# Attention followed by experts on one core: TensorE sums two key tiles of the last unit, the small work of attention is placed anew, and gathered tokens go in 15 tiles of 512 and 4 of 256

**Profile.** The page is one execution under the profiler, slowest core; times in us unless marked ns, Lnnn a source line. Parts: engine busy times, 40 slices in busy tenths (PEclk is TensorE's granted clock), DMA queues, the critical chain, the costliest instruction groups (busy, mean ns, idle before and its releaser), DMA issues. The chain is left out here.

```text
span 2350.9 us, 31432 instructions
## 1 busy us (share of the span) xinstructions
PE 2203.5 (94%) x11224; PEld 1630.4 (69%) x11224; DVE 1271.5 (54%) x2215; ACT 1002.3 (43%) x1617; POOL 1543.8 (66%) x1115
## 2 busy tenths in 40 slices
PE   4799999999999999999964999999999999999997
PEld 3456556655666555666533888888788888888886
DVE  5567777778777777777724555543233323332322
ACT  2255555555555555555432222223334343434331
POOL 3288777887788778878873122116876777777672
PEclk8699999999999999999985999999999999999999
DMA  7444443653446434454105122114354444444432
GB/s 223 99 118 119 119 104 92 169 134 98 110 120 159 122 92 123 121 144 110 41 7 200 41 42 63 46 28 170 118 143 123 146 119 144 121 141 121 141 88 27
DMA packets 254795, 261.54 MB, mean 111 GB/s; under 512 B 121264, under 2 KB 213168, under 8 KB 247344
## 3 DMA queue, kind: packets, MB, share of 16 engines
q1 hardware_dynamic: 228496, 167.17, 26.7%
q0 software_dynamic: 25376, 92.17, 13.9%
q10 hardware_dynamic: 768, 0.20, 0.0%
HBM read 169.43 MB, written 89.84 MB: 110 GB/s over the span
## 5 line engine op out<-in xcount | busy, mean ns | idle before, releaser
L603 POOL TENSOR_TENSOR psum_acc<-psum_acc,PT 128x512 f32<-128x512 f32 x576 | 731.2, 1302 | 42.3 <-ACT PT L666 41.3
L666 ACT ACTIVATE PT<-bank 128x512 f32<-128x512 f32 x768 | 453.5, 599 | 485.5 <-PE bank L925 471.1
L785 DVE TENSOR_REDUCE nm<-bank 128x1 f32<-128x512 f32 x768 | 518.6, 686 | 197.9 <-PE bank L901 191.9
L1472 DVE TENSOR_TENSOR bank<-bank,gated 128x512 f32<-128x512 f32 x156 | 109.2, 700 | 565.8 <-PE bank L1505 565.6
L1505 PE MATMUL bank<-hT_hi,ws_hi 128*128 128x512 f32 x936 | 370.8, 396 | 22.5 <-POOL ws_lo L1161 17.5
L1161 POOL TENSOR_TENSOR ws_lo<-raw,ws_hi 128x2304 fp32r<-128x2304 f32 x57 | 304.0, 5346 | 121.9 <-ACT ws_hi L1256 121.6
L1505 PE MATMUL bank<-hT_lo,ws_hi 128*128 128x512 f32 x936 | 371.6, 397 | 0.0
L1505 PE MATMUL bank<-hT_hi,ws_lo 128*128 128x512 f32 x936 | 371.4, 397 | 0.0
L901 PE MATMUL bank<-K,Q 128*128 128x512 f32 x768 | 332.1, 441 | 12.5 <-DVE nm L785 8.5
L924 PE MATMUL bank<-Q,K 128*128 128x512 f32 x768 | 318.2, 414 | 2.5 <-ACT PT L666 2.4
L925 PE MATMUL bank<-Q,K 128*128 128x512 f32 x768 | 302.8, 394 | 0.0
(11 more groups left out here) (181 smaller groups left out, 3071.6 us busy)
## 6 DMA issues: line engine op xcount, KB each, us to landing
g_rows<-g_flat SPq DMA_DIRECT2D x192, 128.0 KB, 3.9
Q<-q_rows SPq DMA_DIRECT2D x72, 256.0 KB, 3.8
K<-k_rows SPq DMA_DIRECT2D x72, 256.0 KB, 5.2
k_rows<-staging SPq DMA_DIRECT2D x24, 512.0 KB, 3.2
q_rows<-staging SPq DMA_DIRECT2D x24, 512.0 KB, 3.1
g_skewed<-g_rows SPq DMA_DIRECT2D x192, 64.0 KB, 2.4
out<-ring SPq DMA_DIRECT2D x9, 768.0 KB, 3.8
w_hi<-w_split SPq DMA_DIRECT2D x33, 192.0 KB, 3.3
```

The source lines that it names most:

```text
L603: nc.gpsimd.tensor_tensor(psum_acc[:, j, :], slot(s[1] - 1) if kt == 1 else psum_acc[:, j, :], slot(s[1]), ALU.add).then_inc(sum_done, 1)
L666: nc.scalar.activation(PT[:, n % PT_BUFS, :], st_ps[n % ST_BANKS][:, :], ACT.Exp).then_inc(exp_done, 1)
L785: nc.vector.tensor_reduce(nm[:, i % 2, i // 2:i // 2 + 1], mx_ps[i % 2][:, :], AX.X, ALU.max, negate=True).then_inc(mx_done, 1)
L1472: nc.vector.tensor_tensor(u_ps[K % 2][:, :], u_ps[K % 2][:, :], gated[:, K % 2, :], ALU.mult).then_inc(hid_done, 1)
```

**Starting point.**

- time, median of 3 runs: 2351.99 us (2350.94 to 2353.99)
- profiled execution: 2352.72 us
- its span on the core: 2350.9 us
- TensorE matmul busy: 2203.5 us (94%)
- VectorE busy: 1271.5 us (54%)
- ScalarE busy: 1002.3 us (43%)
- GpSimd busy: 1543.8 us (66%)
- longest wait of TensorE for the sums of GpSimd (line 944, denominators; last unit): 10.5 us
- attention stage, about: 0 to 1243 us
- expert stage, about: 1243 us to the end

**Task.**

```python
x = x + conv_ref(ln_c(x), ...)           # x: (4, 32, 32, 384)
#   q, k, v: 12 heads of 32; attn = softmax(q k / sqrt(32) + rel_bias_h + rel_bias_w); out = (attn v) Wp + bp
t = tokens(x)                            # (4, 1024, 384)
t = t + ffn_ref(ln_t(t), ...)

def ffn_ref(x, ...):                     # inner width 768, E, K = 3, 2
    shared_out = (silu(x @ shared_gate) * (x @ shared_up)) @ shared_down
    probs = sigmoid(x @ router_w + routing_bias)
    scores, indices = top_k(probs, 2); scores = scores / scores.sum(-1)
    combine_w = (one_hot(indices, 3) * scores[..., None]).sum(-2)
    out_e = the same network with the weights of each of the 3 routed experts
    return shared_out + einsum("ebsh,bse->bsh", out_e, combine_w)
```

**Change tried.** Three things. First, in the last attention unit GpSimd sums six key tiles instead of eight, and TensorE adds the last two itself while it forms the denominators. Second, the slot numbers of attention's small work are others. Third, gathered tokens go in 15 tiles of 512 (`FULL`) and 4 of 256 (`SHORT`); lists are counted in pieces of 256, and the map on VectorE gives pairs of pieces to full tiles and the rest to short ones. In a short tile all work by token (products, activations, gathers, writes) has half its width or count; the weights are the same as for a full tile. The low part of piece 0 is made by VectorE for the shared expert, and for the last three short tiles, in two halves, so that the semaphore `ws_ready` becomes one for each piece, and GpSimd takes the pieces in the order 1, 0, 2 there. The waits count tiles of 128 tokens instead of whole tiles.

```diff
--- before.py
+++ after.py
@@ -41,25 +41,25 @@
 PT_BUFS = 10
 TILES = HG * QT
 QUADS = TT // 4
-SUMMED = 8
+SUMMED, SUMMED_LAST = 8, 6
 A, B = 0, 1
 G_COLS = 2 * P + SIDE
 G_ROW = 2 * G_COLS
 
 BT_AT, DEN_AT = (-4, -1), 2
-MAX_AT = (0, 1, 2, 2, 3, 4, 5, 6, 8, 8, 9, 10, 11, 12, 12, 14, 15, 15, 16, 16, 17, 19, 20, 21, 22, 22, 23, 23, 24, 25, 26, 26)
-NM_AT = (15, 28)
+MAX_AT = (0, 1, 2, 2, 3, 4, 5, 6, 8, 8, 9, 10, 11, 12, 12, 14, 15, 15, 16, 17, 17, 19, 19, 21, 21, 22, 23, 23, 24, 25, 26, 26)
+NM_AT = (18, 28)
 RECS = 2
-REC_AT, EVAC_AT, HIGH_AT, LOW_AT = (4, 5), 7, 12, 11
-Q_AT = (6, 7)
+REC_AT, EVAC_AT, HIGH_AT, LOW_AT = (4, 5), 7, 11, 12
+Q_AT = (6, 8)
 G_AT = ((9, 12), (11, 13))
-GIN_AT = (20, 22)
-PROJ_AT = ((19, 23, 26, 30), (18, 23, 27, 31))
-K_AT, KIN_AT = (8, 16), (12.5, 20.5)
+GIN_AT = (25, 23)
+PROJ_AT = ((18, 23, 26, 29), (19, 23, 27, 31))
+K_AT, KIN_AT = (8, 17), (13.5, 27.5)
 V_AT, VT_AT = (17, 23), (21, 26)
-V_EARLY, VT_EARLY = (17, 22), (19, 27)
-X_AT, LN_AT = (8, 20), (11, 25)
-T_AT = (23, 25, 25, 25, 27, 33, 34, 39)
+V_EARLY, VT_EARLY = (16, 21), (19, 27)
+X_AT, LN_AT = (6, 15), (13, 25)
+T_AT = (23, 25, 25, 25, 27, 33, 32, 37)
 FIRST = -200
 
 
@@ -147,7 +147,7 @@
                 for i in range(PAIRED):
                     put(("pv", (group - 1) * PAIRED + i), pe=n)
             m, j = divmod(n, HG)
-            if j == HG - 1 and 1 <= m % KT < SUMMED:
+            if j == HG - 1 and 1 <= m % KT < (SUMMED if u < NU - 1 else SUMMED_LAST):
                 put(("sum", m), gp=n)
         if w < NU:
             for i, s in enumerate(MAX_AT):
@@ -278,7 +278,8 @@
 assert [s for s in ORDER["ve"] if s[0] == "max"] == list(MAX)
 
 DENSE = BATCHES * HALVES
-FILLED = 2 * DENSE + ROUTED - 1
+FULL, SHORT = 2 * DENSE - 1, ROUTED + 1
+FILLED = FULL + SHORT
 BLOCKS = DENSE + FILLED
 RING = 4
 LISTS, LIST = ROUTED, 10 * HALF
@@ -939,9 +940,14 @@
                     last.then_inc(pv_done, 1)
                 elif s[0] == "den":
                     u = s[1]
-                    pe.wait_ge(sum_done, (u + 1) * SUMS)
+                    alone = [] if u < NU - 1 else range(NU * KT - KT + SUMMED_LAST, NU * KT)
+                    pe.wait_ge(sum_done, (u + 1) * SUMS - HG * len(alone))
+                    for m in alone:
+                        pe.wait_ge(exp_done, HG * (m + 1))
                     for j in range(HG):
-                        last = mm(ps[j * D:j * D + D, :], ones[:, :], psum_acc[:, j, :], start=True, stop=True)
+                        of = [psum_acc[:, j, :]] + [PT[:, (HG * m + j) % PT_BUFS, :] for m in alone]
+                        for n, tile in enumerate(of):
+                            last = mm(ps[j * D:j * D + D, :], ones[:, :], tile, start=n == 0, stop=n == len(of) - 1)
                     last.then_inc(misc_full, 1)
                 elif s[0] == "proj":
                     u, t = s[1:]
@@ -972,8 +978,14 @@
         hid_lo = sb("hid_lo", [P, 2, HALF], F32R)
         ident = sb("ident2", [P, P])
         above = sb("above", [P, P], BF16)
+        parts = lambda B: QT if B < DENSE + FULL else QT // 2
+        upto = lambda B: sum(parts(b) for b in range(B))
+        gathered = lambda r: (upto(DENSE + r) - upto(DENSE)) * 16
+        fetched = lambda r: sum(parts(DENSE + q) for q in range(r % 2, r + 1, 2)) * 16
+        by_vector = [(0, 0)] + [(n, 0) for n in range(FULL + 2, FILLED + 1)]
         all_ones = sb("all_ones", [P, P], BF16)
         RW = 4
+        CHUNKS = 8
...
@@ -1159,10 +1181,10 @@
             def low_part(n, m):
                 gp.wait_ge(ws_hid, n * PIECES + m + 1)
                 nc.gpsimd.tensor_tensor(ws_lo[:, n % 2, m, :], raw[:, m, :], ws_hi[:, n % 2, m, :].bitcast(F32),
-                                        ALU.subtract).then_inc(ws_ready, 1)
+                                        ALU.subtract).then_inc(ws_ready[m], 1)
 
             def fetch_weights(r, m):
-                gp.wait_ge(ws_ready, r * PIECES + m + 1)
+                gp.wait_ge(ws_ready[m], r + 1)
                 gp.indirect_dma_start(raw[:, m, :], None, w_all[:, :],
                                       bass.IndirectOffsetOnAxis(ap=weight_at[:, r, m:m + 1], axis=0)).then_inc(raw_in[m], 16)
 
...
@@ -1176,13 +1198,14 @@
                                               entry[:, w, c, :], None).then_inc(listed_out, 16)
 
             def fetch_list(r):
-                gp.indirect_dma_start(listed[:, r].rearrange("p c n -> p (c n)"), None, tables(),
+                n = parts(DENSE + r)
+                gp.indirect_dma_start(listed[:, r, 0:n].rearrange("p c n -> p (c n)"), None, tables() if n == QT else short_tables(),
                                       bass.IndirectOffsetOnAxis(ap=list_at[:, r:r + 1], axis=0)).then_inc(listed_in[min(r, 2)], 16)
 
             def fetch_tokens(r):
                 if r >= 2:
-                    gp.wait_ge(t_full, (DENSE + r - 1) * QT)
-                for c in range(QT):
+                    gp.wait_ge(t_full, upto(DENSE + r - 1))
+                for c in range(parts(DENSE + r)):
                     gp.indirect_dma_start(ring[:, r % 2, c, :], None, hn_rows[:, :],
                                           bass.IndirectOffsetOnAxis(ap=listed[:, r, c, 0:1], axis=0)).then_inc(y_in[r % 2], 16)
 
@@ -1192,13 +1215,13 @@
                     for n in range(RING):
                         gp.wait_ge(x_out[n], DENSE // RING * 16)
                 else:
-                    gp.wait_ge(y_out, r * QT * 16)
-                for c in range(QT):
+                    gp.wait_ge(y_out, gathered(r))
+                for c in range(parts(DENSE + r)):
                     gp.indirect_dma_start(out[:, :], bass.IndirectOffsetOnAxis(ap=listed[:, r, c, 0:1], axis=0),
                                           ring[:, 2 + r % 2, c, :], None, compute_op=ALU.add).then_inc(y_out, 16)
 
             spread(0)
-            for m in range(PIECES):
+            for m in range(1, PIECES):
                 low_part(0, m)
             spread(1)
             spread(2)
@@ -1232,8 +1255,8 @@
             for r in range(FILLED):
                 if r + 2 < FILLED:
                     fetch_tokens(r + 2)
-                for m in range(PIECES):
-                    if r + 1 < FILLED:
+                for m in range(PIECES) if (r + 2, 0) not in by_vector else (1, 0, 2):
+                    if r + 1 < FILLED and (r + 2, m) not in by_vector:
                         low_part(r + 2, m)
                     if r + 2 < FILLED:
                         fetch_weights(r + 2, m)
...
@@ -1277,14 +1300,15 @@
                     act.wait_ge(g_full, K + 1)
                     if K >= 2:
                         act.wait_ge(hid_done, K - 1)
-                    nc.scalar.activation(gated[:, K % 2, :], g_ps[K % 2][:, :], ACT.Silu).then_inc(gated_done, 1)
+                    n = parts(B) * P
+                    nc.scalar.activation(gated[:, K % 2, 0:n], g_ps[K % 2][:, 0:n], ACT.Silu).then_inc(gated_done, 1)
                     if B + 1 < BLOCKS and i in T_AT(B + 1):
-                        for t in (2 * T_AT(B + 1).index(i), 2 * T_AT(B + 1).index(i) + 1):
+                        for t in turned(B + 1, i):
...
@@ -1327,9 +1351,16 @@
                 return (g_ps, u_ps)[t % 2][(T_AT(B)[t // 2] + 1) % 2]
 
             def transposed(B, t):
-                ve.wait_ge(t_hi, B * QT + t + 1)
+                ve.wait_ge(t_hi, upto(B) + t + 1)
                 nc.vector.tensor_tensor(hT_lo[:, B % 2, :, t * P:t * P + P], columns(bank_of(B, t)[:, 0:C], CK),
                                         hT_hi[:, B % 2, :, t * P:t * P + P].bitcast(F32), ALU.subtract).then_inc(t_free, 1)
+
+            def low_part(n, m, part, of):
+                cols = slice(part * PIECE // of, (part + 1) * PIECE // of)
+                ve.wait_ge(ws_hid, n * PIECES + m + 1)
+                op = nc.vector.tensor_tensor(ws_lo[:, n % 2, m, cols], raw[:, m, cols], ws_hi[:, n % 2, m, cols].bitcast(F32), ALU.subtract)
+                if part == of - 1:
+                    op.then_inc(ws_ready[m], 1)
 
             def logits(B):
                 ps = g_ps[(route_at[B][1] + 1) % 2][:, 0:QT * 2 * RW].rearrange("p (t a n) -> p t a n", a=2, n=RW)
...
@@ -1417,22 +1448,43 @@
 
             def tile_map():
                 for e in range(ROUTED):
-                    nc.vector.tensor_scalar(over[:, e, :], hundreds, taken[:, e:e + 1], float(-e * LIST), ALU.subtract, ALU.subtract)
-                ve.drain()
-                nc.vector.tensor_scalar(over[:, :, :], over[:, :, :], 0.0, None, ALU.is_lt)
-                ve.drain()
-                nc.vector.tensor_reduce(tiles_of[:, :], over[:, :, :], AX.X, ALU.add)
-                ve.drain()
-                nc.vector.tensor_tensor(until[:, :], tiles_of[:, 0:1], tiles_of[:, 1:2], ALU.add)
-                nc.vector.tensor_scalar(gap[:, :], tiles_of[:, 0:2], float(-P), float(LIST // QT), ALU.mult, ALU.add)
-                ve.drain()
```

(115 more changed lines are left out.)

**Predicted.** TensorE was taken to bound the expert stage. The terms 38.4 - 17 + 8.5 + 3 + 3 - 2 gave 34 us off 2352, so 2318 us, range 2302 to 2334 us, with 0.94 for faster by over 0.2%.

**Effect.** The kernel now needs 1.2% less time.

| | before | after |
|---|---|---|
| time, median of 4 runs each | 2352.19 us (2350.94 to 2353.99) | 2323.61 us (2317.85 to 2326.43) |
| ratio | | 0.9875 (95% interval 0.9854 to 0.9895) |
| span of the profiled execution | 2350.9 us | 2323.1 us |
| its own time | 2352.72 us | 2324.86 us |
| TensorE matmul busy | 2203.5 us | 2172.5 us |

A forecast was written before the change was run, and what follows sets the result against it.

The forecast's parts named there:

- the two largest terms: Gathered tiles: 15 full and 4 half for 18 full removes 38.4 us; GpSimd's unshrunk work gives back 17 us.
- TensorE's work in a short tile is half of a full one: Gathered tiles: a 256 tile costs TensorE 19.4 us against 38.66 us for a full one, removing 38.4 us in all.
- GpSimd gives part of it back: Short tiles: three of four prepare a successor and take about 25 us rather than 19.4, giving back 17 us.
- The end of attention gains 8.5 us: Last attention unit: eight fewer GpSimd sums end 10 us earlier, TensorE's extra products cost 1 to 2 us.
- the price of TensorE's extra products: Attention's end: TensorE's eight extra products were to cost 1 to 2 us.
- VectorE's help with the low parts at the experts' start gains 3 us: Experts' start: VectorE takes one of three low parts, GpSimd starts its two some 2 us later; gain 3 us.
- The switch to gathered tiles costs 2 us: One more list fetch and the longer tile map cost 2 us.
- The tail gains 3 us: Kernel's end: a last tile with two output writes instead of four saves about 3 us.
- The moved small work of attention is worth nothing within 3 us: Attention: new places of its small work were priced at nothing, within 3 us either way.

**Why the prediction was right, and where terms of it were off.**

The prediction said 2318 us, between 2302 and 2334; measured were 2323.61 us. The sign, the main mechanism and the two largest terms held. Of the smaller terms one gave less than priced, one lost time instead of gaining it, and one gave more. The main cause of the gain is that gathered tokens take 15 full and 4 short tiles instead of 18 full ones: with the 18 old tiles and the rest of the change the kernel took 2347.02 us, only 3 us less than the 2350.08 us of the kernel before beside it.

- **TensorE's work in a short tile is half of a full one: right.** Estimated at 19.4 us from the full tile's 38.66; it is 19.9 us where nothing holds it. Products of 256 columns start 0.12 us apart, those of 512 columns 0.23 us. The weight load, as often needed as before, is hidden behind them. The Trainium skill, page "TensorE: Matmul & The Clock Gate", section "Back-to-back issue gap", gives 109 and 216 ns for 256 and 512 columns by its formula for a single matmul at the full clock; the trace is near both, at 120 and 228 ns. For a stream of weight loads and matmuls the same section has about 131 ns at 512 columns, and there the trace does not agree: this is such a stream, at 228 ns.
- **GpSimd gives part of it back: right.** 17 us were foreseen, because each low part of 5.4 us and each weight fetch costs the same for half the tokens, and the third piece's low part stands behind the second's, two fetches and the additions to the output. Measured: 16.1 us. With 7/8 of GpSimd's low parts for the last three tiles left out, the short tiles took 79.8 us instead of 95.9 (from the transposes in the first to the take of the last result), and the kernel 2308.1 us. Putting the additions to the output behind the third low part, with no work left out, gave 2312.0 us. The three short tiles that prepare a successor take 21.3, 28.8 and 25.6 us, 25.2 on average where 25 were foreseen. That they are uneven was not foreseen: the late weights made in the first stop the second for 7.20 us, because the additions of the last full tile, which stand ahead of them, are four and not two.
- **The end of attention gains 8.5 us: mis-sized, 5.7 us.** With eight of GpSimd's sums fewer the wait before the last denominators was to shrink by 10 us, and eight more products on TensorE were to cost 1 to 2 us. The last denominators come 30.4 us behind those of the unit before instead of 39.4 us, 9.0 us earlier. TensorE's wait there fell from 10.46 to 0.72 us, though GpSimd's last sum still ends only 0.1 us ahead of them, at 1217.18 us. The step that failed is the price of TensorE's extra products: from the start of the denominators to the first projection 1223.71 to 1231.94 us became 1217.29 to 1228.97 us, so they cost 3.45 us. The four products of before are eight matmul records in 1.94 us, at a granted clock of 0.50; the twelve of the changed kernel are 24 records in 5.40 us, at 1.00. In the unit before the last, eight such records take 1.07 us at 1.00, and sixteen more at that pace would have cost 2.1 us. They did not keep that pace. Before, the four products were for four different heads in turn; now the three of one head follow each other. Whether this order slows them no run shows.
- **VectorE's help with the low parts at the experts' start gains 3 us: wrong, it loses 0.9 us.** The step took VectorE's next work as free. With both inputs in SBUF, four bias additions that take 2.0 us together took 11.8 us beside GpSimd's low parts, and the next statistics waited for them. The stretch from the experts' first bias addition to the second tile's normalisation took 29.05 us before the change and 29.96 after it. With the low part back on GpSimd it took 28.98 us; with the additions ahead of the low part it took 26.58 us, so the foreseen gain was there, 2.5 us against the kernel before, in the other order.
- **The switch to gathered tiles costs 2 us: right, 2.1 us.** One more list fetch on the chain is 1.25 us; TensorE at half clock in the transposes there (1.28 us for six instead of 0.66) is part of the rest. The longer tile map, which was priced in too, is done some 8 us before the first list fetch and is not on the chain.
- **The tail gains 3 us: 5.1 us.** Two output additions instead of four, and two tiles instead of four taken by VectorE: 14.8 us from that take to the end became 9.8 us.
- **The moved small work of attention is worth nothing within 3 us: held.** With the old places the changed kernel took 2321.95 us, not to be told from 2323.61.

The sum of terms was 34 us; in the pair of profiles the parts due to the change come to 27.7 us: 5.65 at attention's end, -0.9 at the experts' start, -2.1 at the switch, 19.9 in the gathered tiles and 5.1 in the tail. The gathered tiles were foreseen at 38.4 - 17 = 21.4 us. Two stages besides differ by 2.6 us one way (attention up to the last unit) and 2.8 us the other (dense tiles), and nearly cancel. The second has a visible reason: in the kernel before the granted clock was 0.65 and 0.57 in two stretches of 4 us, at 1344 and 1360 us, and in the changed one 1.00 in both.

**What to carry to other kernels.**

Padding is removed by short tiles only as far as work that doesn't shrink with the tile (here weight preparation on GpSimd) still fits in the shorter one: cost it by its queue, in order, up to the first product that needs it. What isn't urgent in that queue, such as writing finished results, goes behind what the next tile waits for; that order alone was worth 9 to 12 us here. When work moves to an idle VectorE, look at what it does right behind it, and whether GpSimd works on SBUF at that time.

**What the runs showed of the hardware that was not expected.**

- VectorE's additions with both inputs in SBUF, begun beside two of GpSimd's subtractions (10.83 us), took nearly as long as those ran: 11.76 us for four that take 1.97 us alone. Begun 1.2 us ahead of three such subtractions (15.66 us), in the kernel before, the same four took 6.83 us. A half of a low part on VectorE, 1.35 us alone, took 4.11 us beside GpSimd's in the third-last tile:

```profile
2246.94 4.11 DVE L1361 TENSOR_TENSOR ws_lo<-raw,ws_hi 128x1152 fp32r<-128x1152 f32 x1 [2.87 <-ACT ws_hi L1279]
...
2256.03 1.35 DVE L1361 TENSOR_TENSOR ws_lo<-raw,ws_hi 128x1152 fp32r<-128x1152 f32 x1
```

  The Trainium skill, page "SBUF — State Buffer", section "Who interferes with whom", states that a VectorE instruction with two SBUF inputs contends with a GpSimd instruction that reads SBUF, since its second input comes through a shared read interface. The traces agree with that rule: the statistics, with one input, took 1.93 us at 1265.60 us beside GpSimd's low parts (1264.50 to 1275.69 us, with the additions first) as they do alone.
- TensorE's clock fell to half in a stop: the granted clock was 1.00 in the first 3.3 us of the wait of 7.20 us, 0.53 in the rest of it and 0.50 in the 3.1 us behind it. There matmuls of 384 columns start 0.32 us apart instead of 0.17, that is 1.2 GHz for 2.4. The granted clock of the whole short tile was 0.88, in the windows view of the changed kernel (stretch, length, busy time of TensorE, weight load, VectorE, ScalarE, GpSimd, then clock, DMA share, GB/s):

```profile
2238.80:2267.60 28.80, 21.61 (x152) 21.31 (x151) 12.51 (x19) 11.30 (x17) 22.59 (x12) 0.88 0.57 171
```

- The same attention code reached its last unit but one between 1181.6 and 1189.7 us in six executions, more than most single terms of the prediction's sum. Marks inside a stage tell small effects where the kernel's time does not.
